# Slot weighing in a graph-attention kernel: four wide VectorE products in place of 128 ScalarE multiplications

**Trace summary.** The page is one execution under the profiler, slowest core; times in us unless marked ns, Lnnn a source line. Parts: engine busy times, 40 slices in busy tenths (PEclk is TensorE's granted clock), DMA queues, the critical chain, the costliest instruction groups (busy, mean ns, idle before and its releaser), DMA issues.

```text
span 532.1 us, 4006 instructions
## 1 busy us (share of the span) xinstructions
PE 237.1 (45%) x1067; PEld 137.4 (26%) x1067; DVE 386.3 (73%) x970; ACT 152.4 (29%) x302; POOL 286.6 (54%) x289
## 2 busy tenths in 40 slices
PE   0000029949996835790566560083065004991000
PEld 0000013428884513330122120062043003761000
DVE  5866997275568799899999999914930389207997
ACT  0382352414421112360999991000000000001100
POOL 9958822950001000177777777776777717770091
PEclk9999999989997575695667755555555555555555
DMA  8990001000000000000000000000321111000002
GB/s 243 203 170 2 0 1 59 2 1 0 1 1 1 1 0 1 31 11 10 11 10 11 11 10 9 11 11 9 109 12 10 10 50 22 10 10 4 0 0 79
DMA packets 28699, 15.24 MB, mean 29 GB/s; under 512 B 24020, under 2 KB 27172, under 8 KB 28164
## 3 DMA queue, kind: packets, MB, share of 16 engines
q1 hardware_dynamic: 20836, 12.03, 8.9%
q0 software_dynamic: 6608, 2.82, 5.5%
q10 hardware_dynamic: 1232, 0.13, 0.3%
HBM read 10.97 MB, written 4.00 MB: 28 GB/s over the span
## 4 chain that ended last, share of the span: by engine, by line
POOL 29%; DVE 13%; issue 10%; PE 8%; DMA 1%; POOLq 0%; ACT 0%; DVEq 0%
POOL stage_c L553 29%; PE bank L967 6%; DVE xin L1753 2%; DVE stage_b L1749 2%; DVE stage_a L1467 2%; PE bank L934 1%; PE bank L801 1%; DVE stage_c L1508 1%; DMA stage_c<-node_rows,senti 1%; DVE xn L1314 0%; DVE stage_a L1694 0%; DVE stage_a L1322 0%; DVE cand L1190 0%; DVE rows L1325 0%; POOLq L558 0%
## 5 line engine op out<-in xcount | busy, mean ns | idle before, releaser
L553 POOL DMA_INDIRECT stage_c<-node_rows,senti x160 | 154.5, 965 | 107.2 <-DVE senti L1375 57.2
L967 PE MATMUL bank<-stage_a 128*128 128x128 bf16 x256 | 65.2, 436 | 94.6 <-DVE stage_a L1467 94.6
L967 PEld LDWEIGHTS bank<-stage_a 128*128 128x128 bf16 x256 | 45.1, 178 | 114.6 <-DVE stage_a L1467 96.0
L743 ACT ACTIVATE stage_a<-stage_a,rows 128x176 f32<-128x176 bf16 x128 | 44.0, 466 | 16.0 <-DVE stage_a L1401 15.8
L1333 DVE MAX8 stage_c<-bank 128x8 f32<-128x192 f32 x128 | 37.7, 349 | 8.7 <-PE bank L902 8.4
L942 PE MATMUL bank<-xnT,w1s 64*128 64x512 f32 x64 | 25.2, 875 | 38.4 <-ACT hid L723 30.9
L569 POOL DMA_INDIRECT stage_c<-slot_rows,taili x32 | 30.2, 944 | 21.7 <-DMA slot_rows<-stage_c 12.3
L1432 DVE TENSOR_REDUCE dslot<-stage_a 128x176 f32<-128x5632 f32 x4 | 38.8, 9702 | 0.0
L1482 DVE TENSOR_TENSOR stage_c<-stage_c,dslot 128x448 f32<-128x448 f32 (+2 forms) x3 | 2.2, 734 | 47.8 <-DMA stage_c<-node_rows,senti 47.8
L1467 DVE TENSOR_TENSOR stage_a<-bank,bdc 128x8192 bf16<-128x8192 bf16 x8 | 34.9, 4419 | 0.1
L902 PE MATMUL bank<-stage_c,owner_w 128*128 128x192 bf16 x128 | 23.7, 284 | 24.8 <-DVE stage_c L1333 24.6
(11 more groups left out here) (336 smaller groups left out, 636.7 us busy)
## 6 DMA issues: line engine op xcount, KB each, us to landing
stage_a<-in_L_conv_protein_pair SPq DMA_DIRECT2D x8, 512.0 KB, 7.9
stage_c<-node_rows,senti POOLq DMA_INDIRECT x160, 2.3
stage_c<-in_L_ffn_edge_index SPq DMA_DIRECT2D x2, 1024.0 KB, 7.5
slot_rows<-stage_c SPq DMA_DIRECT2D x1, 1344.0 KB, 4.7
xin<-in_x SPq DMA_DIRECT2D x1, 1024.0 KB, 13.6
out<-xin SPq DMA_DIRECT2D x2, 352.0 KB, 2.7
stage_c<-slot_rows,taili POOLq DMA_INDIRECT x32, 2.3
slot_rows<-stage_c SPq DMA_DIRECT2D x1, 480.0 KB, 2.5
```

Source lines behind the costliest of these rows:

```text
L553: g.indirect_dma_start(out=gath[:, l, :], out_offset=None, in_=node_rows[:, :], in_offset=bass.IndirectOffsetOnAxis(ap=locali[:, 2, l:l + ...
L743: ins = a_.activation(segd[:, h % 2, j, :], seg[:, j, :], ACT.Copy, scale=rows[:, j, HF + HEADS + h:HF + HEADS + h + 1])
L967: mm = p_.matmul(pair_ps, high[:, :, c], low[:, :, c], start=(b == 0 and c == 0), stop=(b == OHB - 1 and c == PAIRS - 1))
```

**Starting point.**

| what | value |
|---|---|
| time, median of 3 runs | 535.21 us (533.83 to 543.44) |
| the profiled execution: its time, its span | 533.81 us, 532.1 us |
| busy: TensorE, VectorE, ScalarE, GpSimd | 237.1, 386.3, 152.4, 286.6 us |
| chain that ended last: GpSimd L553, the gathers | 28.5% of the span |
| chain that ended last: TensorE L967, the histogram | 6.1% of the span |
| L743, ScalarE's weighing, 128 instructions | 44.0 us, 466 ns each |
| L1432, VectorE's sums, 4 instructions | 38.8 us, 9702 ns each |
| L553, GpSimd's gathers, 160 instructions | 154.5 us, 965 ns each |
| mean granted TensorE clock | 0.698 of full speed |

**Reference program.**

```python
h = (x_flat @ W_gat).reshape(M, HEADS, NUM_EXPERTS)      # HEADS = NUM_EXPERTS = 4
a_src = (h * att_src).sum(-1)
a_dst = (h * att_dst).sum(-1)
e = jax.nn.leaky_relu(a_src[src] + a_dst[dst], negative_slope=0.2)
e_max = jax.ops.segment_max(e, dst, num_segments=M)
ee = jnp.exp(e - e_max[dst])
denom = jax.ops.segment_sum(ee, dst, num_segments=M)
alpha = ee / (denom[dst] + 1e-16)
agg = jax.ops.segment_sum(h[src] * alpha[:, :, None], dst, num_segments=M)
...
scores = _layernorm(agg, ln_gamma, ln_beta).reshape(M, HEADS, NUM_EXPERTS).mean(1)
topk_s, topk_i = jax.lax.top_k(scores, TOP_K)            # TOP_K = 2
w = jax.nn.softmax(topk_s, axis=-1)
for ei in range(NUM_EXPERTS):
    g = jnp.where(topk_i == ei, w, 0.0).sum(-1)
    hh = jax.nn.gelu(x @ W1[ei] + b1[ei], approximate=False)
    out = out + g[..., None] * (hh @ W2[ei] + b2[ei])
```

**Patch.** The ScalarE instructions go away. Each head's weighing becomes one VectorE product of 128 x 5632 (`seg`, bf16, times the node's value, float32, broadcast over the slots, written to `segd` in float32), and its sum follows at once. All four pairs stand ahead of the histogram's sweeps. `wide` broadcasts along a new last axis with stride 0.

```diff
-WEIGH_FROM, WEIGH_EACH = 5, 12
-DSLOT_AT = (4, 7, 9, 20)
...
-        def weigh(h, j):
-
-            if j == 0:
-                act.wait_ge(seg_ready, 1)
-                if h >= 2:
-                    act.wait_ge(dslot_done, h - 1)
-            ins = a_.activation(segd[:, h % 2, j, :], seg[:, j, :], ACT.Copy, scale=rows[:, j, HF + HEADS + h:HF + HEADS + h + 1])
-            if j == NC - 1:
-                ins.then_inc(weighted, 1)
...
-            for n in range((k - WEIGH_FROM) * WEIGH_EACH, (k - WEIGH_FROM + 1) * WEIGH_EACH):
-                if 0 <= n < HEADS * NC:
-                    weigh(n // NC, n % NC)
...
-        for n in range((PAIRS_F - WEIGH_FROM) * WEIGH_EACH, HEADS * NC):
-            weigh(n // NC, n % NC)
...
-            if n in DSLOT_AT:
-                h = DSLOT_AT.index(n)
-                dve.wait_ge(weighted, h + 1)
-                v.tensor_reduce(dslot[:, h], segd[:, h % 2].rearrange("p j l -> p l j"), AX.X, ALU.add) \
-                    .then_inc(dslot_done, 1)
+
+        for h in range(HEADS):
+            v.tensor_tensor(segd[:, h % 2], seg, wide(rows[:, :, HF + HEADS + h], SLOTS), ALU.mult).then_inc(weighted, 1)
+            dve.wait_ge(weighted, h + 1)
+            v.tensor_reduce(dslot[:, h], segd[:, h % 2].rearrange("p j l -> p l j"), AX.X, ALU.add).then_inc(dslot_done, 1)
 
         compact(clamped, ccand, CH3, NCH3, TAKE3, between=between_sweeps, rounds=range(1, TAKE3 // 8))
...
-        between_sweeps(DSLOT_AT[-1])
         dve.wait_ge(dslot_done, HEADS)
```

**After the run.** The edit cost 4.4% of the run time.

The changed kernel took 563.48 us (median of ten runs, 555.82 to 573.23); the kernel before, timed beside it, 539.48 us (ten runs, 533.83 to 551.58). The ratio is 1.0438, with a 95% interval of 1.036 to 1.0515: slower. The profiled execution took 555.62 us with a span of 553.9 us, where that of before had 533.81 us and 532.1 us: 21.8 us more in the span.

What follows compares the result with a forecast made beforehand. The prediction took GpSimd's row of gathers, on the chain of waits, to bound the kernel around the change. Four held gathers of about 5.4 us, 21.6 us, added to 535.2 us gave 556.8 us; it predicted 557 us, range 550 to 561.

Steps and rivals of the forecast that it cites:

- the gathers end last: GpSimd's row of gathers ends last around the change, with 29% of the span on the chain, last landing at 426.9 us.
- each product takes about 6.02 us on VectorE: Four new VectorE products of 5632 columns: 6.02 us for a pass over as many columns, about 24.1 us added.
- each product holds one gather for about 5.4 us: GpSimd's gathers under the products: each product holds one until it ends, about 5.4 us, four times, 21.6 us.
- VectorE's own 24.1 us vanish in its waits: VectorE's waits before two scan parts: the first takes 17.4 us of product time, the second's 29.3 us the remaining 6.7.
- The rival forecast: Products with a bf16 and a broadcast operand do not hold GpSimd; time stays about 535 us; within 2% got 0.13.
- the histogram's tail does not gain by ScalarE's early end: Histogram's tail and its TensorE clock do not depend on ScalarE's early end, so hardly any gain; faster got 0.02.
- the base of the sum: The whole kernel's time before the change, taken as 535.2 us, to which 21.6 us of held gathers were added.

**Why the prediction was right in its mechanism and too low in its time.**

The main cause of the measured slowdown: each of the four products reads two operands from SBUF, and while such a product runs on VectorE, a GpSimd gather (one of the indirect DMAs) begun under it stands still until about its end. The four gathers took 6.20, 6.49, 6.49 and 6.48 us in place of 0.94 us, 21.9 us more in all, and the span grew by 21.8 us (532.1 to 553.9 us). With one operand of the products moved to PSUM and nothing else changed but the copy there, no gather was held by a product and the span came back to 535.0 us.

The Trainium skill names such a contention in "SBUF — State Buffer": by the section "Who interferes with whom" a VectorE instruction with two SBUF inputs contends with a GpSimd instruction that reads SBUF, and by the section "Summary: rules for kernel authors" the second one to issue "fully blocks" until the first finishes. By that rule the trace agrees: the gathers take their row numbers from SBUF (`senti`), and each gather that began under a product was held to about the product's end (gather end 282.53 us, product end 281.71 us). The section "Who interferes with whom" of this page of the Trainium skill also reports a probe in which VectorE's `tensor_tensor` did not stall a DMA; here the indirect DMAs that GpSimd issues were held for 5.26 to 5.55 us each, and the measurement decides.

Step by step:

- That the gathers end last, so that a delay of theirs is a delay of the end: right. The landing of the last gather began 21.7 us later, and the span grew by 21.8 us.
- That each product takes about 6.02 us on VectorE: right, 6.015 us.
- That each product holds one gather for about 5.4 us, 21.6 us in all: right in mechanism and size, 5.26 to 5.55 us, 21.9 us. That the sum came within 0.3 us is in part luck. The gathers began 0.34 us behind three of the products and 0.63 us behind the first, where half of the 1.25 us spacing was assumed, and each lost about 0.13 us less than was left of its product; the two errors partly cancel. The 0.34 us came three times for a reason: the row of gathers starts anew behind each product, so the next product, 9.6 us of sum later, meets it at the same place.
- That VectorE's own 24.1 us vanish in its waits: right for the changed kernel. Its waits for the gathers ahead of the first two scan parts (VectorE's work on the gathered slots) were 15.6 and 29.3 us, and 17.4 and 29.3 us before. The rival forecast, that without holds the time would stay as before, missed 2.9 us of span: with the values in PSUM the first scan part began 6.2 us later, and one gather under its scans lost 3.3 us. VectorE had the room, but its instructions then met other gathers; that the later start is the reason was not tested.
- That the histogram's tail does not gain by ScalarE's early end: right. Its last 128 matmuls, after 39.9 us without one, took 32.58 us at a granted clock of 0.50, the 1.2 GHz level; before, after 39.7 us without one, 32.47 us at 0.50.
- The step that failed is the last, the base of the sum and the range around it. The 21.6 us were added to 535.2 us, the median of three runs, and the sum of 556.8 us got a range of 550 to 561 us, which left hardly any room for how far executions of one kernel lie apart. Ten runs of the same kernel before had a median of 539.48 us and went from 533.83 to 551.58 us. The changed kernel's median, 563.48 us, lay 2.5 us above the range. Of its 6.7 us above the forecast, the base makes up 4.3 us (539.48 in place of 535.21 us), and the other 2.4 us are what the two medians differ by, 24.0 us, beyond the forecast 21.6 us. Where these 2.4 us come from stays open: the ratio's interval, 3.6% to 5.2%, holds both the 21.8 us (4.1%) of the profiled executions and the 24.0 us. The profiled execution of the changed kernel, 555.62 us, lies inside the range, as does 535.21 us times the measured ratio of 1.0438, 558.7 us.

**What to carry to other kernels.**

Where GpSimd's DMAs pace a stage, look at every VectorE instruction beside them for two SBUF inputs: here its cost was not its time on VectorE, which had room, but the stop of one gather for as long as the instruction ran. One operand in PSUM took the stop away at no cost in the instruction (6.01 us either way), and cutting each product in eight brought the gathers' loss from 21.9 to 6.4 us. Neither made the kernel faster than before: with the values in PSUM it took 540.09 us beside 538.21 us, and the ratio's interval, 0.9993 to 1.0224, leaves open whether that is a loss. A forecast of a few per cent needs the spread of the times it starts from as much as the sum.

**What was not expected of the hardware.**

A row of short VectorE instructions with two SBUF inputs can hold a gather over many of them. With the products' values in PSUM, one gather stood for 4.23 us under a row of 20 scans that lasted 6.96 us together, although in the kernel before four gathers went through the same row in 1.08 to 1.21 us each:

```profile
374.70 6.83 DVE L1508 TENSOR_TENSOR_SCAN stage_c<-stage_c 128x112 f32<-128x112 f32 x20
```

```profile
375.79 1.21 POOL L553 DMA_INDIRECT stage_c<-node_rows,senti  x1 [0.30 <-issue]
377.31 1.08 POOL L553 DMA_INDIRECT stage_c<-node_rows,senti  x1 [0.30 <-issue]
378.69 1.09 POOL L553 DMA_INDIRECT stage_c<-node_rows,senti  x1 [0.31 <-issue]
380.08 1.08 POOL L553 DMA_INDIRECT stage_c<-node_rows,senti  x1 [0.30 <-issue]
```

Eight pieces of a product, 6.5 us together, also let four gathers through. What decides whether a gather gets in between two such instructions stays open; no run was made for it.

One gather that was already running when such a product began was not held. With only the second product reading both operands from SBUF, the gather begun at 275.51 us took 0.94 us although the product began at 275.75 us, and the product took its 6.01 us too; the gather begun behind it, at 276.76 us, took 5.82 us.
